# Storing each split expert piece one tile behind its split in a graph-convolution and expert kernel

### Which function is being tuned?

```python
# graph layer, on layer-normed x; 40000 edges, 8 relations
out = x @ root + bias
for r in range(8):
    mask = (edge_type == r)
    sums = segment_sum(x[src] * mask[:, None], dst, n)
    cnt  = segment_sum(mask, dst, n)
    out += (sums / maximum(cnt, 1)[:, None]) @ weight[r]
z = concatenate([out, x], axis=1) @ w_gate + b_gate
x = x0 + tanh(out) * z + x * (1 - z)
# expert layer: top 2 of 8 experts, F = 512
h = relu(einsum('bsd,efd->bsef', tgt, W1) + b1)
o = einsum('bsef,edf->bsed', h, W2) + b2
x = x + layer_norm(tgt + sum_e(o * router_w), gamma, beta)
```

### What does the change do?

SyncE issues the two stores of a piece at the first tile behind the one of its split. Before, it issued them at the tile of the next piece, which is two tiles on where pieces stand two apart, and one tile on where they stand at adjoining tiles. The load of a later piece keeps its place, with a wait of its own for the low part whose input it overwrites. The two stores wait, as before, for the high and the low part to be made.

```diff
         EXPERT_PIECE = {at: p for p, at in enumerate(X_AT[:X_PIECES])}
+        STORED_PIECE = {(c + (m + 1) // TILES, (m + 1) % TILES): p for (c, m), p in EXPERT_PIECE.items()}
...
                         if p == 0:
                             sp.wait_ge(counts_ready, 1)
                             load_expert_piece(0)
-                        if p is not None and p >= 1:
-                            store_expert_piece(p - 1)
+                        made = STORED_PIECE.get((c, m))
+                        if made is not None:
+                            store_expert_piece(made)
                         if p is not None and p + 1 < X_PIECES:
+                            if p >= 1:
+                                sp.wait_ge(x_lo_done, p)
                             load_expert_piece(p + 1)
-                        if p == X_PIECES - 1:
-                            store_expert_piece(p)
                         if isinstance(c, int):
                             ahead = look_batch(c, m, -1)
                             if ahead is not None:
                                 load_spread(ahead)
```

### What did one profiled run look like?

The page is one execution under the profiler, slowest core; times in us unless marked ns, Lnnn a source line. Parts: engine busy times, 40 slices in busy tenths (PEclk is TensorE's granted clock), DMA queues, the critical chain, the costliest instruction groups (busy, mean ns, idle before and its releaser), DMA issues. The chain is left out here.

```text
span 2308.0 us, 27801 instructions
## 1 busy us (share of the span) xinstructions
PE 2059.9 (89%) x9485; PEld 1610.2 (70%) x9485; DVE 1338.3 (58%) x2373; ACT 818.4 (35%) x1068; POOL 914.9 (40%) x805
## 2 busy tenths in 40 slices
PE   6999988899999999989999999899899199999910
PEld 5777767678888888867677677676588177888800
DVE  7578576742222222149999988889798522222158
ACT  3111121123222222235655666666444033333311
POOL 0000055546555554047777777677100111000034
PEclk9999999999999999999999999999999599999955
DMA  5222366667777777678988889884465779774163
GB/s 173 97 77 82 113 221 218 196 241 249 249 252 260 259 251 251 231 257 300 317 284 285 315 305 317 291 308 159 120 193 158 320 209 342 290 300 190 43 247 121
DMA packets 159197, 524.55 MB, mean 227 GB/s; under 512 B 33578, under 2 KB 33962, under 8 KB 157024
## 3 DMA queue, kind: packets, MB, share of 16 engines
q1 hardware_dynamic: 84752, 313.16, 38.1%
q0 software_dynamic: 70432, 195.65, 26.1%
q10 hardware_dynamic: 3888, 14.16, 1.5%
HBM read 403.66 MB, written 148.94 MB: 239 GB/s over the span
## 5 line engine op out<-in xcount | busy, mean ns | idle before, releaser
L195 PE MATMUL psum<-w_hi,xnT_hi 128*128 128x512 f32 (+1 forms) x1600 | 433.0, 406 | 12.9 <-PEq L400 6.4
L195 PE MATMUL psum<-w_lo,xnT_hi 128*128 128x512 f32 (+1 forms) x1600 | 425.3, 396 | 0.0
L195 PE MATMUL psum<-w_hi,xnT_lo 128*128 128x512 f32 (+1 forms) x1600 | 415.0, 393 | 0.0
L791 POOL DMA_INDIRECT sorted_rows<-acc x313 | 334.7, 1069 | 116.4 <-issue 85.8
L195 PEld LDWEIGHTS psum<-w_hi,xnT_hi 128*128 128x128 f32 (+1 forms) x1600 | 299.9, 191 | 84.4 <-issue 9.8
L195 PEld LDWEIGHTS psum<-w_lo,xnT_hi 128*128 128x128 f32 (+1 forms) x1600 | 299.7, 187 | 74.5
L195 PEld LDWEIGHTS psum<-w_hi,xnT_lo 128*128 128x128 f32 (+1 forms) x1600 | 296.9, 186 | 73.5
L760 DVE TENSOR_TENSOR acc<-acc 128x1024 fp32r<-128x1024 f32 x64 | 78.8, 1231 | 374.0 <-DMA split_experts<-acc 220.1
L521 ACT ACTIVATE work<-psum 128x512 f32<-128x512 f32 (+1 forms) x150 | 89.8, 599 | 546.9 <-PE psum L195 480.2
L883 POOL DMA_INDIRECT w_lo<-y_rows,sort_row x176 | 230.8, 1311 | 94.5 <-issue 57.8
L883 POOL DMA_INDIRECT w_hi<-y_rows,sort_row x176 | 235.0, 1335 | 61.9 <-issue 53.2
(11 more groups left out here) (278 smaller groups left out, 2643.5 us busy)
## 6 DMA issues: line engine op xcount, KB each, us to landing
split_experts<-acc SPq DMA_DIRECT2D x128, 512.0 KB
ring<-split_experts SPq DMA_DIRECT2D x16, 4096.0 KB, 15.1
w_raw<-in_wchunks SPq DMA_DIRECT2D x88, 512.0 KB
y_rows<-work SPq DMA_DIRECT2D x144, 256.0 KB
acc<-in_wchunks SPq DMA_DIRECT2D x64, 512.0 KB
o_rows<-o_s ACTq DMA_DIRECT2D x27, 512.0 KB
work<-local_rows SPq DMA_DIRECT2D x26, 384.0 KB
acc<-in_bias SPq DMA_DIRECT2D x10, 512.0 KB, 5.0
```

The lines of the kernel that those rows point to most:

```text
L195: i = pe.matmul(to[:rm, :], x_[:, k, m * P:m * P + rm], w_[:, s, k * HALF:(k + 1) * HALF], start=(n == 0), stop=(n == 3 * KD - 1))
L791: pool.indirect_dma_start(sorted_dram, IndirectOffsetOnAxis(ap=e_dest[:, c:c + 1], axis=0), e_rec[:, c, :], None, bounds_check=BLOCKS * P ...
```

### How fast was the old version?

| | |
|---|---|
| Median of 3 executions | 2311.53 us (2309.03 to 2311.81) |
| The profiled execution's own time | 2309.76 us |
| Its span in the profile | 2308.0 us |
| Mean granted TensorE clock | 0.951 |
| TensorE (PE) busy | 2059.9 us (89%) |
| VectorE (DVE) busy | 1338.3 us (58%) |
| ScalarE (ACT) busy | 818.4 us (35%) |
| GpSimd (POOL) busy | 914.9 us (40%) |
| DMA | 524.55 MB, mean 227 GB/s |

### What did the forecast say?

VectorE was taken to hold TensorE back in the looks, TensorE itself to bound the rest. Of 35.7 us lost in the looks, 26 us were to come back, with nothing elsewhere: 2285 us, between 2274 and 2302.

### Faster or slower?

The kernel now needs 1.6% less time.

| | before | after |
|---|---|---|
| Median of 4 executions | 2311.67 us (2309.03 to 2315.40) | 2276.73 us (2271.10 to 2277.34) |
| Profiled execution, its own time | 2309.76 us | 2276.24 us |
| Its span | 2308.0 us | 2274.5 us |

The ratio of after to before is 0.9843, with a 95% interval of 0.9825 to 0.9861: the kernel became 34.9 us faster, which is 1.6% and clear of the noise.

What follows compares the result with a forecast made beforehand.

Steps and rivals of the forecast that it cites:

- The change acts on two different stretches, and only the one with the looks counts.: Chunks 4 to 14: behind the last look TensorE never stops, so earlier stores bring nothing; in the looks VectorE holds it back.
- VectorE reads the look only behind the low part.: Looks: VectorE's in-order queue stands still 4.42 us before the low part, and only then reads the look.
- TensorE stops twice and then runs on at a lower clock.: Looks: TensorE waits 2.24 and 1.15 us, then eight matmuls take 3.64 us, elsewhere about 2.1; some 4.9 us lost per pair.
- Three quarters of an estimated loss of 35.7 us come back, 26 us.: Looks: 26 tiles took 203.4 us, undisturbed 167.7, so 35.7 us are lost; three quarters counted on, 26 us.
- GpSimd's scatter is given nothing in the sum.: GpSimd's scatter keeps its pace and ends near the start of chunk 15; nothing allowed for it.
- The rival: SyncE is held by the low part and issues batches of edge columns late, 2325 us.: Looks: SyncE issues batches and row stores later, TensorE waits about 0.5 us more per tile, 2325 us; slower given 0.05.

### Why was the prediction right?

The forecast was 2285 us, between 2274 and 2302; the kernel took 2276.73 us, against 2311.67 before.

**The main cause.** Some terms first. Beside the products of the relation stage, the expert weights are split piece by piece: ScalarE writes a high part, VectorE a low part, and SyncE stores both. In chunks 4 to 6 there is also a "look" in each tile: VectorE compares a batch of edge columns, TensorE multiplies it in 12 short matmuls, and VectorE reads the result, which frees the place for TensorE's next look. In these chunks TensorE was held back by VectorE, and VectorE stood still in front of low parts, for 28.1 us because a low part was still being stored and for 26.3 us because ScalarE had not made the high part, which waited for stores too, for 14.8 us. VectorE's queue runs in order, so the read of the look behind that low part came late, and TensorE stopped for it. The change issues the stores a tile earlier, and no wait for a store is left there: from one tile of chunk 4 to the end of the looks, the same 929 matmuls took 203.39 us before and 166.77 after. The Trainium skill, in "Perfetto Trace Analysis", section "Optimization Strategy", says that the same gap repeating on the engine that should be saturated can mean that there is not enough on-chip memory for the next tile, and names the number of buffers. The trace agrees: with a second pair of buffers and every store left where it was, the kernel took 2277.70 us.

**The change acts on two different stretches, and only the one with the looks counts.** This held. With the early stores beside the looks alone the kernel took 2274.84 us against 2310.65, and with them everywhere but beside the looks 2310.68 us. In this last kernel VectorE waited 144.3 us less for stores behind the looks, and none of it showed in the time, since TensorE was busy for all of that stretch already.

**VectorE reads the look only behind the low part.** This held. With the low part made one tile later, and all stores and buffers left as they were before, VectorE no longer waited at a low part and the kernel took 2285.66 us. ScalarE's own wait for the stores grew from 14.8 to about 31 us in the looks meanwhile, so that wait was not what held TensorE. Seven tenths of the gain came from this alone; in the rest VectorE waited 21.1 us for batches of edge columns that landed late.

**TensorE stops twice and then runs on at a lower clock.** This held. The mean granted clock of the stretch was 0.94 before and 1.00 after, of a full clock of 2.4 GHz; eight matmuls after a double stop took 3.64 us against 2.09 us, and the granted clock in them was 0.51, which is the level of 1.2 GHz. Of the 36.6 us that went, 23.0 us were idle time and 13.6 us longer busy time, and most of the latter is the clock. The eight matmuls behind six of the double stops took 3.29 to 3.76 us each time, 8.3 us more together than six times 2.09, and the slow rows next to them add some 2.5 us: 10 to 11 us, as an estimate from these rows. The rest comes with a stop at full clock too: with the low part made later, TensorE was busy for 1.6 us longer in seven single stops, at a mean clock of 1.00. The Trainium skill, in "TensorE: Matmul & The Clock Gate", section "Part 1: The HAM clock gate", says that the gate passes either half or all of the pulses, by how busy the array has been. The trace agrees on the two levels, with 0.51 behind a double stop and 0.99 right after it; a single stop of 1.15 us was followed by eight matmuls in 2.11 us.

**Three quarters of an estimated loss of 35.7 us come back, 26 us.** This is the step that was mis-sized. All of it came back: 36.6 us in the looks, 34.9 us in the whole time. The forecast held back a quarter because VectorE would still wait for eviction and high part, and its reads would end close to when TensorE wants them. It does still wait for high parts, 18.4 us from 277 to 449 us, and the reads do end close: the last operation of a read began at 293.83 us, and TensorE began the look at 293.97. But TensorE needs the second half of a read only at the seventh of a look's 12 matmuls, and close was enough; it had no stop in the whole stretch. VectorE's own work, 147.20 us, leaves 19.6 us of room in 166.77. The loss itself was a little larger than estimated, as 26 undisturbed tiles took 166.77 us and not 167.7.

**GpSimd's scatter is given nothing in the sum.** That held too: the stretch from the last look into the gather stage took 521.05 us in both kernels. After the change the last scatter began at 885.2 us. Ten tiles of 5.57 us back from the end of the last relation matmul at 960.7, chunk 15 began at about 905 us (an estimate), 20 us behind that.

**The rival: SyncE is held by the low part and issues batches of edge columns late, 2325 us.** It did not come about, and no kernel here shows it. After the change SyncE waited for low parts 8.1 us in 11 times from 283 to 448 us, at most 1.0 us each, where the forecast had allowed some 3 us; the high part was ready 0.1 us before the stores were issued, and the compare never waited for a batch. Where it did wait, it was for another reason: with the low part made later SyncE issued batches right behind TensorE's look, and waited for a low part only 0.4 us in all, yet one batch, issued 3.1 us behind the load of a piece that stood behind two stores, was compared only 6.96 us after its issue. With two buffers and the stores in the same places, the compare waited 8.6 us.

**What lies between 36.6 and 34.9 us.** The first number is from one profiled execution of each kernel, the second from the medians. The two profiled executions differ by 33.5 us: the first matmul of the gather stage on gathered rows came 38.0 us earlier, but from it to the last of its kind it was 624.5 us after the change and 620.8 before. With the early stores beside the looks alone, an execution had the same shift ahead of that stage (38.1 us), and a gather stage of 620.5 us. So it is taken as variation between executions, which lie between 2271.10 and 2277.34 us.

### What carries over to other kernels?

Idle time of a helper engine counts only in the stretch where the busiest engine waits for it: take windows per stretch first, and ask of each wait which stretch it lies in. A wait for a buffer in an in-order queue costs what stands behind it, not what it guards; it can be taken away by an earlier store, by a second buffer, or in most part by making the waiting piece a tile later. Look at what else then has to be waited for: with two buffers and with the later low part VectorE's compare waited for batches, after the change it did not. Count the slower clock after a stop with the stop itself; here it added some 10 us to 23.0 us of idle time.

### What did the runs show of the hardware?

Beside the looks, wherever eight matmuls took over 2.3 us instead of 2.1, two stops in a row had come before them, and never a single stop. Single stops of 0.68 to 1.15 us in several looks left the mean clock of the stretch at 1.00 (in the kernel with two buffers, and in the one with the low part later). Two in a row, of 1.41 and 1.15 us, the second ahead of the last six matmuls of a look, were followed by eight matmuls in 3.42 us. The kernel before shows it:

```profile
328.17 0.57 PE L572 MATMUL psum<-acc,work 128*128 128x160 f16 x6 [1.41 <-DVE psum L721]
329.89 0.91 PE L572 MATMUL psum<-acc,work 128*128 128x160 f16 x6 [1.15 <-DVE psum L721]
330.53 3.42 PE L195 MATMUL psum<-w_hi,xnT_hi 128*128 128x512 f32 x8
```

The granted clock tells it too. These are windows of the kernel before, of the slow matmuls behind the first of the double stops and of the ones that follow, and, in the third line, of matmuls that follow a single stop of 0.74 us:

```profile
299.20:302.50 3.30, 3.30 (x11) 2.65 (x9) 3.30 (x14) 0.00 (x0) 2.16 (x2) 0.51 0.45 151
302.60:306.30 3.70, 3.70 (x17) 2.87 (x15) 2.77 (x17) 0.00 (x0) 0.18 (x1) 0.99 0.97 346
314.60:318.20 3.60, 3.60 (x18) 2.95 (x17) 3.60 (x15) 0.00 (x0) 2.99 (x3) 1.00 0.63 171
```

The clock falls to 1.2 GHz behind this double stop, and is back at 2.4 GHz within a tile. The length of the stops does not tell which double stop does this. In the kernel before, six of seven did; the seventh, of 0.37 and 1.15 us, was followed by eight matmuls in 2.11 us. In the kernel with early stores everywhere but beside the looks, seven of eight did: stops of 1.60 and 1.15 us were followed by eight matmuls in 2.09 us, and stops of 0.59 and 1.15 us by eight in 3.23 us. What else decides it stays open.

Over the whole stretch, 3.2 us of idle time (two buffers) went with 0.6 us of longer busy time, 6.2 us (the low part later) with 1.6 us, and 23.0 us (before) with 13.6 us.
